# Four buffers, row numbers in SBUF and groups of eight steps for the rows of x at the edges' destinations

## The diff under test

`GROUP_STEPS` is 8: each of passes three to nine does eight steps in a group, spread over six of its seven chunks (two chunks hold two), 784 in all; pass ten has none. The step has four buffers for the loaded destinations, the rows of x and the sums, while the compare's result and the PSUM tile stay at two. The row numbers are copied once, at the end of pass two, from DRAM into one partition of SBUF, and ScalarE reads them there. Loads run four steps ahead, the store comes four steps after the load, and a store is still issued only when the one before it has landed.

```diff
-STEPS = 8 * CHUNKS * GROUPS
+GROUP_STEPS = 8
+STEPS = 7 * GROUP_STEPS * GROUPS
+STEP_SLOTS = 4
+CHUNK_STEPS = ((0,), (1,), (2,), (3, 4), (5,), (6, 7), ())
...
+        step_rows = late[:, 0:STEPS * STEP_SLOTS].bitcast(i32)
...
+                    sp.wait_ge(look_done, T)
+                    sp.dma_start(step_rows[0:1, :], step_at[0:STEPS, :].rearrange("(o k) h -> o (k h)", o=1)).then_inc(steps_loaded, 16)
...
             def load_step(k, h):
-                edge, node = step_at_edge(k), step_at_node(k)
+                edge = act.value_load(step_rows[0:1, ds(k * STEP_SLOTS, 1)], min_val=0, max_val=LAST_TILE * P)
+                node = act.value_load(step_rows[0:1, ds(k * STEP_SLOTS + 1, 1)], min_val=0, max_val=LAST_TILE * P)
                 act.wait_ge(step_mm, k + 1)
...
             def store_step(k, h):
-                edge = step_at_edge(k)
+                edge = act.value_load(step_rows[0:1, ds(k * STEP_SLOTS, 1)], min_val=0, max_val=LAST_TILE * P)
                 act.wait_ge(step_added, k + 3)
-                act.wait_ge(step_stored, 16 * (k + 2))
+                act.wait_ge(step_stored, 16 * (k + STEP_SLOTS))
...
-            with act.Fori(2, (STEPS - STEPS_9) // 2) as i:
-                for h in range(2):
-                    load_step(2 * i + h, h)
-                    store_step(2 * i + h - 3, 1 - h)
+            with act.Fori(1, STEPS // STEP_SLOTS) as i:
+                for h in range(STEP_SLOTS):
+                    load_step(STEP_SLOTS * i + h, h)
+                    store_step(STEP_SLOTS * i + h - STEP_SLOTS, h)
...
-                    k = STEPS - STEPS_9 + CHUNKS * g + c
-                    load_step(k, k % 2)
-                    store_step(k - 3, (k - 3) % 2)
...
-            def step_sums(k, h):
-
-                dve.wait_ge(step_mm, k + 3)
+            def step_sums(k, e):
+
+                h = e % STEP_SLOTS
+                dve.wait_ge(step_mm, k + 5)
                 dve.wait_ge(step_added, k + 2)
                 dve.wait_ge(step_stored, 16 * (k + 1))
...
+                    own = () if isinstance(s, int) and s in (1, K_STEPS - 1) else CHUNK_STEPS[c]
+
+                    def beside_scan(t):
+                        if beside is not None:
+                            beside(t)
+                        if len(own) == 2 and t % CH == 1:
+                            step_sums(at + own[0], own[0])
+                            step_columns(at + own[1], own[1])
+
+                    if own:
+                        step_columns(at + own[0], own[0])
                     dve.wait_ge(scaled, done + 2)
-                    scan_chunk(s, i, b, c, rows_c, beside)
-                    if stepping:
-                        step_sums(k, h)
+                    scan_chunk(s, i, b, c, rows_c, beside_scan)
+                    if own:
+                        step_sums(at + own[-1], own[-1])
```

More of the change, by code:

```diff
@@ L78, in build_program @@
     step_edges, step_nodes = dram("step_edges", [STEP_COLS * P]), dram("step_nodes", [STEP_COLS * P])
-    step_at = [dram(f"step_at{h}", [1, STEP_COLS * P], i32) for h in range(2)]
+    step_at = dram("step_at", [STEP_COLS * P, STEP_SLOTS], i32)
     in_rows = dram("in_rows", [NP], i32)
@@ L134, in build_program @@
         step_x = [first_rows[:, 2 * P + h * D:2 * P + (h + 1) * D] for h in range(2)]
-        step_dst = [sb(f"step_dst{h}", [P, P]) for h in range(2)]
-        step_sum = [sb(f"step_sum{h}", [P, D]) for h in range(2)]
+        step_dst = [sb(f"step_dst{h}", [P, P])[:, :] for h in range(2)]
+        step_sum = [sb(f"step_sum{h}", [P, D]) for h in range(STEP_SLOTS)]
         step_i, step_j, step_k = (sb(n, [P, STEP_COLS]) for n in ("step_i", "step_j", "step_k"))
-        step_ij = [sb(f"step_ij{h}", [P, STEP_COLS], i32) for h in range(2)]
+        step_ij = sb("step_ij", [P, STEP_COLS, STEP_SLOTS], i32)
         first_of_t = sb("first_of_t", [P, T], i32)
@@ L161, in build_program @@
         assert 2 * LOOK * P + 8 * T <= 4 * U * D
+        step_rows = late[:, 0:STEPS * STEP_SLOTS].bitcast(i32)
+        at = STEPS * STEP_SLOTS
+        step_dst += [late[:, at + h * P:at + (h + 1) * P] for h in range(2)]
+        step_x += [late[:, at + 2 * P + h * D:at + 2 * P + (h + 1) * D] for h in range(2)]
+        assert at + 2 * P + 2 * D <= 2 * U * D
         src_slot = [sb(f"src_slot{b}", [P, U]) for b in range(2)]
@@ L259, in build_program @@
             passed_by prep_ps table_step graph_step weights_step scaled ln_step ln_act f_row f_norm
-            e_step zeroed x_copied steps_made steps_kept steps_loaded hot_ready step_mm step_added step_stored""".split()
+            e_step zeroed x_copied steps_kept steps_loaded hot_ready step_mm step_added step_stored""".split()
         (const_pads, const_zeros, const_all, prep, first_ready, src_loaded, in_loaded, weights_loaded,
@@ L269, in build_program @@
          scaled, ln_step, ln_act, f_row, f_norm, e_step, zeroed, x_copied,
-         steps_made, steps_kept, steps_loaded, hot_ready, step_mm, step_added, step_stored) = [sem(n) for n in names]
-        (idx_loaded, x1_stored, m_idx, m_rows, m_ea, m_val_loaded, m_got, tot_stored, step_loaded, adds_done, e_added, src_stored,
+         steps_kept, steps_loaded, hot_ready, step_mm, step_added, step_stored) = [sem(n) for n in names]
+        (idx_loaded, x1_stored, m_idx, m_rows, m_ea, m_val_loaded, m_got, tot_stored, adds_done, e_added, src_stored,
          m_add_loaded, msum_stored, self_stored, sums_kept, e_idx_loaded, e_loaded, e_x1_loaded, e_gathered, out_stored,
-         tail_stored, self_loaded) = [
+         self_loaded) = [
             [sem(f"{n}{b}") for b in range(2)] for n in
-            ("idx_loaded x1_stored m_idx m_rows m_ea m_val_loaded m_got tot_stored step_loaded adds_done e_added src_stored "
+            ("idx_loaded x1_stored m_idx m_rows m_ea m_val_loaded m_got tot_stored adds_done e_added src_stored "
              "m_add_loaded msum_stored self_stored sums_kept e_idx_loaded e_loaded e_x1_loaded e_gathered out_stored "
-             "tail_stored self_loaded").split()]
+             "self_loaded").split()]
+        step_loaded = [sem(f"step_loaded{h}") for h in range(STEP_SLOTS)]
         gathered = [[sem(f"gathered{b}{c}") for c in range(CHUNKS)] for b in range(2)]
@@ L459, in one_step @@
                 if isinstance(s, int) and s == 1:
-                    sp.wait_ge(steps_made, 4)
+                    sp.wait_ge(weights_step, 4)
                     for table, t in ((step_edges, step_i), (step_nodes, step_j)):
                         sp.dma_start(table.rearrange("(c p) -> p c", p=P), t[:, :]).then_inc(steps_kept, 16)
-                    for h in range(2):
-                        sp.dma_start(step_at[h][0, :].rearrange("(c p) -> p c", p=P), step_ij[h][:, :]).then_inc(steps_kept, 16)
-                    sp.wait_ge(steps_kept, 16 * 5)
+                    sp.dma_start(step_at.rearrange("(c p) h -> p c h", p=P), step_ij[:, :, :]).then_inc(steps_kept, 16)
+                    sp.wait_ge(steps_kept, 16 * 4)
                     sp.dma_start(step_edge[:, :], step_edges[0:STEPS].partition_broadcast(P)).then_inc(steps_loaded, 16)
@@ L494, in _ @@
                 sp.wait_ge(src_stored[b], 16 * PAIRS)
-            sp.wait_ge(step_stored, 16 * (STEPS + 2))
+            sp.wait_ge(step_stored, 16 * (STEPS + STEP_SLOTS))
             sp.wait_ge(scanned, T * K_STEPS)
@@ L589, in node_tail @@
                 sp.dma_start(out[ds(FULL * T + NS * Q * y, NS * Q), :].rearrange("(o q) d -> o q d", o=1),
-                             e_out[b][FULL:FULL + 1]).then_inc(tail_stored[b], 16)
+                             e_out[b][FULL:FULL + 1]).then_inc(msum_stored[b], 16)
             def free_out(y, b, tails):
@@ L597, in free_out @@
                     if tails:
-                        sp.wait_ge(tail_stored[b], 8 * (y - b + 2))
+                        sp.wait_ge(msum_stored[b], 8 * ROUNDS + 8 * (y - b + 2))
                     sp.sem_inc(out_freed, 1)
@@ L622, in _ @@
             for b in range(2):
-                sp.wait_ge(tail_stored[b], 16 * ((TAILS + 1 - b) // 2))
+                sp.wait_ge(msum_stored[b], 8 * ROUNDS + 16 * ((TAILS + 1 - b) // 2))
             with sp.Fori(0, (NROUNDS - first) // 2) as k:
@@ L819, in _ @@
                 load_look(c)
[L820 to L829, removed]
+            act.wait_ge(weights_step, 8)
             def load_step(k, h):
-                edge, node = step_at_edge(k), step_at_node(k)
+                edge = act.value_load(step_rows[0:1, ds(k * STEP_SLOTS, 1)], min_val=0, max_val=LAST_TILE * P)
+                node = act.value_load(step_rows[0:1, ds(k * STEP_SLOTS + 1, 1)], min_val=0, max_val=LAST_TILE * P)
                 act.wait_ge(step_mm, k + 1)
@@ L836, in load_step @@
                 act.dma_start(step_x[h], xp[ds(node, P), :]).then_inc(step_loaded[h], 16)
-                act.dma_start(step_dst[h][:, :], dst_vals[ds(edge, P)].partition_broadcast(P)).then_inc(step_loaded[h], 16)
```

(79 more changed lines are left out.)

## What the kernel has to compute

```python
def step(h, _):                                    # 10 times, h starts as x
    msgs = h[edge_src] * edge_weight[:, None]
    agg = segment_sum(msgs, edge_dst, num_segments=N_NODES)
    return 0.9 * agg + 0.1 * x, None
...
msg_in = concatenate([nodes[s], e], axis=-1)       # s = senders, then receivers
messages = mlp(msg_in, msg_layers)
aggr = segment_sum(messages, r)
return mlp(h_nodes + eps * h_nodes + aggr, node_layers)
```

## Baseline

| what | value |
|---|---|
| time, median of 2 runs | 11,009.72 us (11,007.41 to 11,012.03) |
| profiled execution: time, span | 11,006.18 us, 11,004.6 us |
| busy: GpSimd, VectorE, TensorE, ScalarE | 48%, 44%, 30%, 12% |
| granted TensorE clock | 0.52 of full speed |
| DMA | 697.90 MB, 63 GB/s on average |

### Its profile

How to read it: one execution, slowest core, us unless ns; L and a number is a source line. 1 busy time by engine, 2 the same in 40 slices (tenths; PEclk the granted TensorE clock), 3 DMA queues, 4 the chain that set the end, 5 groups by cost and what they waited for, 6 DMA issues and landing times. The chain is left out here.

```text
span 11004.6 us, 114230 instructions
## 1 busy us (share of the span) xinstructions
PE 3326.0 (30%) x12596; PEld 2426.9 (22%) x12596; DVE 4818.0 (44%) x14882; ACT 1280.0 (12%) x3140; POOL 5268.9 (48%) x5181
## 2 busy tenths in 40 slices
PE   6531000000000000000000000111187777666588
PEld 1100000000000000000000000111166666554476
DVE  8754222222222222222222222333367777555588
ACT  0000000000000000000000000011133333333344
POOL 7777543542543543543443444433256666644300
PEclk6555555555555555555555555555555555555555
DMA  5632221221221222222222222211134444333354
GB/s 158 182 69 54 52 47 42 51 48 41 52 46 42 50 46 45 48 48 44 48 48 45 48 46 47 43 39 39 41 63 63 65 65 65 57 95 95 100 137 123
DMA packets 1278635, 697.90 MB, mean 63 GB/s; under 512 B 887833, under 2 KB 1140473, under 8 KB 1277811
## 3 DMA queue, kind: packets, MB, share of 16 engines
q0 software_dynamic: 215680, 193.40, 12.6%
q1 hardware_dynamic: 615101, 340.10, 11.0%
q10 hardware_dynamic: 447478, 161.13, 6.2%
HBM read 409.08 MB, written 304.09 MB: 65 GB/s over the span
## 5 line engine op out<-in xcount | busy, mean ns | idle before, releaser
L673 POOL DMA_INDIRECT got<-run_sums,idx x3528 | 3368.3, 955 | 3250.6 <-DVE sums L1166 2176.0
L1661 PE MATMUL ps<-first_row_t 128*128 128x64 f32 x1568 | 540.4, 448 | 6089.5 <-DVE first_row_t L1146 6079.1
L1153 DVE SCALAR_TENSOR_TENSOR step_sum<-step_sum,step_keep,ps 128x64 f32<-128x64 f32 x784 | 219.7, 280 | 4040.8 <-DMA dst_x<-step_sum 4039.0
L1661 PEld LDWEIGHTS ps<-first_row_t 128*128 128x128 f32 x1568 | 393.2, 312 | 6239.5 <-DVE first_row_t L1146 6228.7
L1166 DVE SCALAR_TENSOR_TENSOR sums<-sums,same,got 128x64 f32<-128x64 f32 x3528 | 1005.8, 285 | 401.8 <-issue 29.3
L871 ACT ACTIVATE late<-sums,end 128x64 f32<-128x64 f32 x392 | 104.2, 336 | 7751.3 <-DVE sums L1166 7751.3
L741 POOL DMA_INDIRECT aggr_src<-xw,m_add x392 | 648.2, 1654 | 132.9 <-issue 98.7
L1743 PEld LDWEIGHTS ps<-mean_h,xw 128*128 128x128 f32 x3136 | 625.0, 304 | 147.5 <-issue 147.5
L1743 PE MATMUL ps<-mean_h,xw 128*128 128x1 f32 x3136 | 632.8, 332 | 0.0
L731 POOL DMA_INDIRECT xw<-run_sums,m_src x392 | 399.9, 1020 | 457.8 <-PE ps L1709 314.2
L761 POOL DMA_INDIRECT xw<-totals,e_idx x392 | 389.2, 993 | 409.5 <-DMA e_idx<-first_of 285.9
(11 more groups left out here) (243 smaller groups left out, 7058.6 us busy)
## 6 DMA issues: line engine op xcount, KB each, us to landing
run_sums<-sums SPq DMA_DIRECT2D x882, 128.0 KB, 1.8
got<-run_sums,idx POOLq DMA_INDIRECT x3528, 2.7
step_dst<-dst_vals ACTq DMA_DIRECT2D x784, 64.0 KB, 2.9
aggr_src<-zeros ACTq DMA_DIRECT2D x28, 896.0 KB
first_row_t<-xp ACTq DMA_DIRECT2D x784, 32.0 KB, 1.8
dst_x<-step_sum ACTq DMA_DIRECT2D x784, 32.0 KB
totals<-xw SPq DMA_DIRECT2D x196, 128.0 KB, 2.2
src_x<-got SPq DMA_DIRECT2D x14, 896.0 KB, 6.0
```

The source lines that it names most:

```text
L673: pool.indirect_dma_start(got[b][:, t, :], None, table, OFF(ap=idx[b][:, t:t + 1], axis=0)).then_inc(gathered[b][t // CH], 16)
L1661: M(ps_step[h], step_hot[h], step_x[h], start=True, stop=True).then_inc(step_mm, 1)
```

## On the chip

Run time went down by 25.7%.

The kernel takes 8,184.52 us (8,183.64 to 8,185.41, 2 runs) against 11,009.72 us: a ratio of 0.7433, 95% interval 0.7415 to 0.7451, 2,825 us saved. The forecast was 8,450 us with a range of 8,300 to 8,900 us: the direction held, the gain was larger than the range allowed.

The account below looks back on a forecast made before the run. GpSimd's gathers, with ScalarE close behind, were to bound the passes: 1,087 + 3,750 (seven passes) + 550 (pass ten) = 5,387 us, then 3,059 us unchanged, about 8,450 us; range 8,300 to 8,900 us.

Parts of the forecast that it names:

- VectorE's wait for the store: At the step's sum in passes three to ten: 4,039 us, with ScalarE's queue of row-number loads behind the store.
- the gathers set the passes once that is gone: GpSimd's gathers, 35.4 us a group of 28, should set the passes, with ScalarE close behind.
- ScalarE's step will take 4.3 to 5.3 us: ScalarE's queue: three pointer loads (3.1 us) go, reads shorten, so eight steps cost 34 to 42 us a group.
- stay close behind the gathers, which costs 40 us: Passes three to nine: ScalarE's lag behind the gathers adds 40 us in all.
- A pass takes 530 us, as pass two did: Passes three to nine: seven at 530 us, taken from pass two, make 3,750 us with ScalarE's lag.
- The passes with steps begin at 1,087 us: Start of pass three, taken from its first sum at 1,086.8 us.
- Pass ten is set by the gathers, 550 us: Pass ten without steps: VectorE is busy only 299 us in 850 us, so the gathers bound it at 550 us.
- Four buffers take the landings off VectorE's path: The step's store and loads: their landing leaves VectorE's path as long as ScalarE keeps 4.3 to 5.3 us a step.
- The stretch behind them: After the end of the passes: the last 3,059 us are not touched and stay unchanged.
- The rival of no gain: Step still bound by its store at 8.75 us, 6,860 us in seven passes: 11,550 us; slower by over 2%, chance 0.02.
- The smaller miss: ScalarE's step at 5.3 us would give about 8,950 us; no chance of its own given.

## Review

### Why the forecast had the main mechanism and missed the size

**The main cause**, 2,324 of the 2,825 us, is where the row numbers lie. ScalarE read three of them for each step, and in its loop each read from DRAM cost 1.04 us for a pointer and 0.63 us for the number. One step took 8.5 us of ScalarE's queue, longer than the 5.0 us in which GpSimd gathers the chunk that the step is tied to, four gathers of 1.25 us. From SBUF a read is 0.28 us and has no pointer: three such reads save 4.2 of the 4.8 us by which the step fell to 3.7 us. With only the row numbers moved to SBUF, in the kernel otherwise as before, passes three to nine fell from 838 to 507 us each, as with the whole change (506 us). With the row numbers alone put back in DRAM the changed kernel took 11,286 us, 951 us for each of these passes. Most of what a read saves is the pointer; whether a table left in DRAM and read without the pointer would have been enough was not run. The Trainium skill (DMA: Bandwidth & Descriptors, section "Latency and other measured facts") gives a floor of about 600 ns for a tensor_load; the 0.63 us from DRAM in the loop agrees, while 0.46 us at a constant address and 0.28 us from SBUF lie below it, and the measurement decides.

**The second cause**, 494 of the 2,825 us, is pass ten. There ScalarE scales each scanned chunk, and the step's load and store stood behind that in its program, while VectorE waited for the store: with fast reads alone pass ten still took 982 us in place of 1,004 us, and with the scaling put one chunk later and the store one step earlier, moved together, 521 us. The change takes the steps out of this pass: 510 us.

Step by step, as the forecast put it:

- *VectorE's wait for the store comes from ScalarE's queue behind it, and the gathers set the passes once that is gone.* Right for passes three to nine. GpSimd's waits for VectorE's scan fell from 2,176 to 9 us before its gathers, and the 4,039 us of VectorE's waits for the store are 33 us.
- *ScalarE's step will take 4.3 to 5.3 us and stay close behind the gathers, which costs 40 us.* This failed. The forecast named 0.46 us for a read without the pointer, where from SBUF it took 0.28 us. Its 4.3 to 5.3 us do not come out of its own figures either: 8.75 us less three pointers of 1.04 us is 5.6 us, and 5.1 us with reads of 0.46 us. The step is 3.7 us, eight are 29.6 us in a group of 35.4 us of gathers, and no lag was seen.
- *A pass takes 530 us, as pass two did.* This failed, and it is the term that was mis-sized most and alone took the time below the range: 7 x 23.7 = 166 us. The 530 us ran from the fix-up before pass two to the first sum of pass three, which comes 14 us after pass two's own fix-up (1,072.5 us). From fix-up to fix-up pass two took 516 us, and passes three to nine take 506.3 us. Of the 10 us by which pass two is longer, 7.5 us lie between its fix-up and its first gather, 11.8 us in place of 4.2 us in pass three, as GpSimd waits 8.8 us for the fix-up to land before another gather of that pass. With the 40 us of lag the seven passes were put at 3,750 us and took 3,544 us. The forecast's own 35.4 us for the gathers of a group, 14 x 35.4 = 496 us a pass, was the nearer yardstick.
- *The passes with steps begin at 1,087 us.* The same 14 us once more: they begin at 1,072 us.
- *Pass ten is set by the gathers, 550 us.* The bound was right, the size is 509.7 us. The forecast read it from VectorE's low busy time and did not see that ScalarE's order had held this pass up.
- *Four buffers take the landings off VectorE's path.* They were not needed: with two buffers the changed kernel took 8,179.6 us. At 3.7 us a step the waits that two buffers leave, 126 us, fall into VectorE's slack, and GpSimd's gathers waited 8 us in all for its scan.

The terms add up: 15 us at the start, 206 us in the seven passes and 40 us in pass ten make the passes end 261 us before the forecast 5,387 us. The stretch behind them was forecast unchanged and is, 3,056 us after 3,059 us. The rival of no gain, a step still bound by its store, needed ScalarE to stay slow; something like it, 11,286 us, came about where the reads were put back in DRAM. The smaller miss, ScalarE at 5.3 us and 8,950 us in all, does not come out of the forecast's figures: 784 x 5.3 = 4,155 us of steps give 1,087 + 4,155 + 550 + 3,059 = 8,851 us. The 8,950 us also lay outside its own range.

### What to carry to other kernels

A wait that the profile charges to a DMA may be the lateness of its issue: look at what the issuing queue does between two issues, register reads too, before buffers are added. Where a loop reads addresses on a queue that others wait for, try the table in SBUF, which took a read here from 1.67 to 0.28 us; and where one queue does both compute and transfers, see that no transfer that another engine waits for stands behind a wait for that engine. When a pass without the extra work is used as the yardstick, measure it from the same event to the same event.

### What the runs showed of the hardware that was not expected

- A register read on ScalarE's queue took 0.28 us from SBUF at an address held in a register. From DRAM it took 0.63 us and, with the address in a register, a pointer read of 1.04 us ahead of it; with a constant address, in pass ten of the kernel before, 0.46 us and no pointer read.
- At a DMA share of 0.38, in the stretch from 1,120 to 1,900 us after the change, the gathers kept the pace that they had at a share of 0.29 in pass two: 610 instructions of GpSimd in 780 us, the gap between two passes included, are one in 1.28 us, against one in 1.26 us.
